# A graph-attention layer on one core: the feed-forward tail placed in other turns of TensorE, and two VectorE operands in PSUM

## What was changed

In front of a tile's stage 0, TensorE now does the output projection of the tile before (it stood in stage 2) and the first half of `down` (it stood behind the V sums of stage 0). Single rows of `down` and `up`, or `turn_att`, go ahead of the last V pair of stages 0, 2 and 1. In stages 0 to 2 `turn_sum` follows both halves of `sum_d`. ScalarE copies each tile's q to PSUM in the last group of the tile before, and writes a second set of exponents to PSUM; VectorE reads both there. The output projection shares the bank of the turns, and both halves of `up` share one bank. Left out of the diff are the names of the semaphores and the set-up of three registers.

```diff
@@ -204,15 +204,16 @@
         qkv_ps = bank[3:6]
         scT_ps, sc_ps = bank[0][:, 0:2 * P], bank[0][:, 2 * P:2 * P + 2 * SH]
         vT_ps, acc_ps = bank[1], bank[7]
-        wo_ps, y_ps = bank[3], bank[4]
-        h_ps = bank[5:7]
+        wo_ps, y_ps, h_ps = turn_ps, bank[3], bank[4]
+        q_ps = bank[5]
+        prv_ps = bank[6][:, 0:SH].rearrange("p (s h) -> p s h", s=SUB)
 
...
@@ -645,10 +647,17 @@
                 act.wait_ge(S["acc_ready"], groups)
                 act.copy(vT_sb, vT_ps[:, :]).then_inc(S["vT_sb_ready"], 1)
 
+            def take_q(u):
+
+                act.wait_ge(S["q_loaded"], u * 16 + 16)
+                act.copy(q_ps[:, :], row_q[:, bass.ds(act.snap(q_at, min_val=0, max_val=C), C)]).then_inc(S["q_ready"], 1)
+                act.reg_mov(q_at, act.snap(act.snap(q_at) * -1 + C))
+
             def exponents():
 
                 act.wait_ge(S["sc_ready"], now)
-                act.activation(pr[:, 0:GROUP + 1, :], sc[:, :, :], ACT.Exp).then_inc(S["p_ready"], 1)
+                act.activation(pr[:, 0:GROUP + 1, :], sc[:, :, :], ACT.Exp)
+                act.activation(prv_ps, sc[:, 3:3 + SUB, :], ACT.Exp).then_inc(S["p_ready"], 1)
                 act.drain()
 
             def weigh(pair, reg, freed, t=None, first=False):
@@ -684,7 +693,7 @@
                     act.wait_ge(S["y_done"], k)
                 act.wait_ge(H_DONE[a], k)
                 for c in range(HT // 2):
-                    ps = h_ps[a][:, c * P:(c + 1) * P]
+                    ps = h_ps[:, c * P:(c + 1) * P]
                     half_b = b1_half[:, a * HT // 2 + c:a * HT // 2 + c + 1]
                     act.activation(hT[:, a * HID // 2 + c * P:a * HID // 2 + (c + 1) * P], ps, ACT.Identity, bias=half_b, scale=0.5)
                     last = act.activation(ps, ps, ACT.Tanh, bias=half_b, scale=0.5)
@@ -698,6 +707,12 @@
                             turn_z2(act.snap(older))
                         act.nop()
                 take_scT()
+                if i is not None:
+                    act.reg_sub(left, left, 1)
+                    with act.If(act.snap(left) < 2):
+                        with act.If(t < NT - 1):
+                            take_q(t + 1)
+                        act.nop()
                 if i is None:
                     with act.If(t > 0):
                         weigh(3, was, groups)
@@ -722,8 +737,10 @@
                 act.reg_mov(was, at)
                 act.reg_mov(at, act.snap(act.snap(act.snap(at) + HALF) % (RING * HALF)))
 
+            take_q(0)
             with tiles(act) as t:
                 act.reg_mov(count, load_count(act, t))
+                act.reg_mov(left, count)
                 body(t, None)
                 with act.Fori(1, act.snap(count, min_val=3, max_val=NBLK)) as i:
                     body(t, i)
@@ -920,14 +937,13 @@
 
             def products():
 
-                q = row_q[:, bass.ds(dve.snap(q_at, min_val=0, max_val=C), C)]
                 kv_in = slots(at)
                 dve.wait_ge(S["scT_ready"], groups)
                 for pair in range(PAIRS):
                     of = slice(2 * pair, 2 * pair + 2)
                     dve.wait_ge(LANDED[pair], now)
                     last = dve.tensor_tensor(prods[:, of, :], kv_in[:, of, 0:C],
-                                             q.unsqueeze(1).broadcast_to([P, 2, C]), ALU.mult)
+                                             q_ps[:, :].unsqueeze(1).broadcast_to([P, 2, C]), ALU.mult)
                     if pair % 2:
                         last.then_inc(PRODS[pair // 2], 1)
 
@@ -939,7 +955,7 @@
                     dve.wait_ge(SUMMED[s // 2], groups)
                     dve.tensor_tensor(vw[:, s:s + 2, :].rearrange("p s (h d) -> p s h d", h=HEADS),
                                       kv_in[:, s:s + 2, C:2 * C].rearrange("p s (h d) -> p s h d", h=HEADS),
-                                      pr[:, s + 1:s + 3, :].unsqueeze(3).broadcast_to([P, 2, HEADS, D]),
+                                      prv_ps[:, s - 2:s, :].unsqueeze(3).broadcast_to([P, 2, HEADS, D]),
                                       ALU.mult).then_inc(V_READY[s // 2], 1)
 
             def scale():
@@ -984,7 +1000,7 @@
 
                 of = slice(a * HID // 2, (a + 1) * HID // 2)
                 dve.wait_ge(H_ACT[a], k)
-                dve.scalar_tensor_tensor(hT[:, of], h_ps[a][:, :], 1.0, hT[:, of], ALU.add, ALU.mult).then_inc(H_READY[a], 1)
+                dve.scalar_tensor_tensor(hT[:, of], h_ps[:, :], 1.0, hT[:, of], ALU.add, ALU.mult).then_inc(H_READY[a], 1)
 
             def summed(reg):
                 return s_all[:, bass.ds(dve.snap(reg, min_val=0, max_val=C), C)]
@@ -1037,7 +1053,7 @@
 
             def body(t, stage):
                 if stage == 0:
-                    hold(S["q_loaded"], t * 16 + 16)
+                    hold(S["q_ready"], t + 1)
                 products()
                 if stage == 0:
                     with dve.If(t > 0):
@@ -1294,73 +1311,92 @@
                     last = pe.transpose(turn_ps[:, c * P:(c + 1) * P], z2n[:, c * P:(c + 1) * P], ident[:, :])
                 last.then_inc(S["z2_turned"], 1)
 
-            def up(k, a):
-
-                if a == 0:
+            def up(k, a, rows=range(HT // 2)):
+
+                if a == 0 and rows[0] == 0:
                     pe.wait_ge(S["z2_sb"], k)
-                for m in range(a * HT // 2, (a + 1) * HT // 2):
+                if a == 1 and rows[0] == 0:
+                    pe.wait_ge(H_READY[0], k)
+                for m in (a * HT // 2 + row for row in rows):
                     for c in range(KT):
-                        last = pe.matmul(h_ps[m // 4][:, (m % 4) * P:(m % 4 + 1) * P], W1_sb[:, c, m * P:(m + 1) * P],
+                        last = pe.matmul(h_ps[:, (m % 4) * P:(m % 4 + 1) * P], W1_sb[:, c, m * P:(m + 1) * P],
                                          z2T[:, c * P:(c + 1) * P], start=c == 0, stop=c == KT - 1)
-                last.then_inc(H_DONE[a], 1)
-
-            def down(k, a):
-
-                pe.wait_ge(H_READY[a], k)
+                if rows[-1] == HT // 2 - 1:
+                    last.then_inc(H_DONE[a], 1)
+
+            def down(k, a, rows=range(HT // 2)):
+
+                if rows[0] == 0:
+                    pe.wait_ge(H_READY[a], k)
                 if a == 0:
                     pe.wait_ge(S["y_taken"], k)
-                for m in range(a * HT // 2, (a + 1) * HT // 2):
+                for m in (a * HT // 2 + row for row in rows):
                     last = pe.matmul(y_ps[:, :], hT[:, m * P:(m + 1) * P], W2_sb[:, m, :], start=m == 0, stop=m == HT - 1)
-                if a == 1:
+                if a == 1 and rows[-1] == HT // 2 - 1:
                     last.then_inc(S["y_done"], 1)
 
             def body(t, stage):
+                if stage == 0:
+                    with pe.If(t > 1):
+                        pe.reg_add(projected, projected, 1)
+                        out_proj(pe.snap(projected))
+                        with pe.If(t > 2):
+                            pe.reg_add(oldest, oldest, 1)
+                            down(pe.snap(oldest), 0)
+                    pe.nop()
                 if stage == 1:
                     with pe.If(t > 1):
                         pe.reg_add(older, older, 1)
                         turn_z2(pe.snap(older))
                     pe.nop()
                 sum_d(0)
+                if stage < 3:
+                    sum_d(1)
                 if stage == 0:
                     with pe.If(t > 0):
                         turn_sum()
-                    sum_d(1)
                     turn_scores()
                     with pe.If(t > 0):
                         sum_v(0)
                         sum_v(1)
                         sum_v(2)
+                        with pe.If(t > 2):
+                            down(pe.snap(oldest), 1, range(1))
                         sum_v(3)
-                        with pe.If(t > 2):
-                            pe.reg_add(oldest, oldest, 1)
-                            down(pe.snap(oldest), 0)
                     with pe.If(t > 2):
-                        down(pe.snap(oldest), 1)
+                        down(pe.snap(oldest), 1, range(1, HT // 2))
                     pe.nop()
-                else:
-                    if stage == 1:
-                        with pe.If(t > 0):
-                            turn_sum()
-                    else:
-                        turn_sum(stage == 2)
-                    sum_d(1)
+                if stage == 1:
+                    with pe.If(t > 0):
+                        turn_sum()
                     turn_scores()
                     sum_v(0)
                     sum_v(1)
                     sum_v(2)
+                    with pe.If(t > 0):
+                        turn_att(t)
                     sum_v(3)
-                if stage == 1:
                     with pe.If(t > 1):
                         up(pe.snap(older), 0)
+                    pe.nop()
```

(32 more changed lines are left out.)

## What the kernel has to compute

```python
# x (4096, 512), 131072 edges src -> dst (dst sorted), 8 heads of D = 64, HID = 1024
z = _ln(x, ln1_g, ln1_b)
q, k, v = ((z @ W + b).reshape(L, H, D) for W, b in ((Wq, bq), (Wk, bk), (Wv, bv)))
scores = einsum('ehd,ehd->eh', q[row], k[col]) * D ** -0.5 + edge_attr_8
p = exp(scores - segment_max(scores, row)[row])
alpha = p / segment_sum(p, row)[row]
out = segment_sum(alpha[:, :, None] * v[col], row)
x1 = x + out.reshape(L, C) @ Wo + bo
y = x1 + silu(_ln(x1, ln2_g, ln2_b) @ W1 + b1) @ W2 + b2
return layernorm(x + y)          # row = src, col = dst, as the call passes them
```

## Where the time went without the edit

| quantity | value |
|---|---|
| time, median of 3 | 3926.87 us (3922.55 to 3929.72) |
| profiled execution: time, span | 3917.42 us, 3915.7 us |
| busy: PE, DVE, ACT, POOL | 3023.7, 2742.1, 1743.2, 2638.1 us |
| mean granted TensorE clock | 0.862 |
| PE idle before L1245 (`sum_d`), from 1700 to 3900 us | 211.0 us |
| PE idle before L1263 (`sum_v`), same stretch | 73.8 us |
| PE idle before L1253 (`turn_scores`), same stretch | 63.7 us |

### One profiled run, no edit

The page is one execution under the profiler, slowest core; times in us unless marked ns, Lnnn a source line. Parts: engine busy times, 40 slices in busy tenths (PEclk is TensorE's granted clock), DMA queues, the critical chain, the costliest instruction groups (busy, mean ns, idle before and its releaser), DMA issues.

```text
span 3915.7 us, 82087 instructions
## 1 busy us (share of the span) xinstructions
PE 3023.7 (77%) x18783; PEld 2332.0 (60%) x18783; DVE 2742.1 (70%) x6413; ACT 1743.2 (45%) x6426; POOL 2638.1 (67%) x2550
## 2 busy tenths in 40 slices
PE   4477777777767776476788878888888888888888
PEld 3344444444444443466677767777777676767775
DVE  9877767777776776455667767767767676766765
ACT  0011211121121111355666666766666666667664
POOL 0077777777777777676777777777766666666660
PEclk9987777777776777788999999998999999999999
DMA  6032322332233223766778787778687877777770
GB/s 257 34 85 73 86 75 74 77 86 76 75 85 79 69 75 88 265 235 230 236 270 276 245 279 271 269 264 284 221 278 250 272 250 265 250 255 265 241 251 30
DMA packets 273795, 719.21 MB, mean 184 GB/s; under 512 B 83219, under 2 KB 83411, under 8 KB 273510
## 3 DMA queue, kind: packets, MB, share of 16 engines
q0 software_dynamic: 211776, 585.54, 45.3%
q1 hardware_dynamic: 61990, 133.38, 11.3%
HBM read 717.02 MB, written 72.96 MB: 202 GB/s over the span
## 4 chain that ended last, share of the span: by engine, by line
PE 30%; POOL 19%; issue 18%; DVE 9%; DMA 8%; ACT 6%; DVEq 6%; ACTq 2%; POOLq 1%; SPq 0%; PEld 0%; PEldq 0%
POOL records L385 15%; PE bank L1245 11%; DMA records<-region_c,pos_i 7%; ACT region_c L667 6%; PE bank L1303 5%; PE bank L1313 5%; POOL region_a L498 3%; DVEq L235 3%; PE bank L1288 2%; PE bank L1263 2%; DVE region_c L929 2%; DVE region_c L779 2%; PE bank L1273 1%; DVE region_c L878 1%; ACTq L667 1%
## 5 line engine op out<-in xcount | busy, mean ns | idle before, releaser
L498 POOL DMA_INDIRECT region_a<-kv,cols x1160 | 1349.0, 1163 | 513.2 <-issue 433.1
L385 POOL DMA_INDIRECT records<-region_c,pos_i x1024 | 1035.3, 1011 | 527.8 <-issue 513.5
L667 ACT ACTIVATE region_c<-region_a,pr 128x64 f32 x4640 | 1154.9, 336 | 33.3 <-issue 33.3
L929 DVE TENSOR_TENSOR region_c<-region_a,region_c 128x1024 f32 x580 | 674.7, 1220 | 341.9 <-issue 217.2
L1245 PE MATMUL bank<-ident,region_c 128*128 128x128 f32 x4640 | 650.6, 300 | 280.5 <-DVE region_c L929 280.3
L1245 PEld LDWEIGHTS bank<-ident,region_c 128*128 128x128 f32 x4640 | 617.5, 199 | 310.1 <-issue 291.6
L1263 PE MATMUL bank<-ident,region_c 128*128 128x128 f32 x4640 | 568.2, 276 | 77.0 <-ACT region_c L667 77.0
L1263 PEld LDWEIGHTS bank<-ident,region_c 128*128 128x128 f32 x4640 | 515.9, 143 | 110.8 <-ACT region_c L667 110.8
L1189 PE MATMUL bank<-region_c 64*128 64x64 f32 x2048 | 340.5, 333 | 203.8 <-issue 185.5
L1189 PEld LDWEIGHTS bank<-region_c 64*128 64x128 f32 x2048 | 321.8, 244 | 291.0 <-issue 263.8
L597 ACT COPY region_c<-region_a 128x64 f32 x128 | 32.3, 253 | 1003.2 <-DMA records<-region_c,pos_i 1003.2
(11 more groups left out here) (160 smaller groups left out, 3288.6 us busy)
## 6 DMA issues: line engine op xcount, KB each, us to landing
region_a<-srcT SPq DMA_DIRECT2D x128, 256.0 KB, 3.5
region_a<-kv,cols POOLq DMA_INDIRECT x1160, 5.8
region_a<-hiT SPq DMA_DIRECT2D x128, 128.0 KB, 3.7
x_rows<-region_c SPq DMA_DIRECT2D x32, 512.0 KB
records<-region_c,pos_i POOLq DMA_INDIRECT x1024
kv<-region_a SPq DMA_DIRECT2D x32, 512.0 KB
records<-region_c SPq DMA_DIRECT2D x32, 480.0 KB, 14.8
region_a<-in_x_dram SPq DMA_DIRECT2D x32, 256.0 KB, 4.1
```

Source lines behind the costliest of these rows:

```text
L385: pool.indirect_dma_start(records, bass.IndirectOffsetOnAxis(ap=pos_i[j % 2][:, s:s + 1], axis=0), rec_w[j % 2][:, s, :], None).then_inc(S ...
L498: pool.indirect_dma_start(KV[r][:, s, :], None, kv, bass.IndirectOffsetOnAxis(ap=cols[r][:, s:s + 1], axis=0), bounds_check=L - 1, oob_is_ ...
L667: last = act.activation(vw[:, s, of], v_part[:, s, C + hd * D:C + (hd + 1) * D], ACT.Copy, scale=pr[:, s + 1, hd:hd + 1])
L929: last = dve.tensor_tensor(prods[:, of, :], kv_in[:, of, 0:C], q.unsqueeze(1).broadcast_to([P, 2, C]), ALU.mult)
```

## Forecast, written ahead of the run

TensorE was taken to bound the attention part inside a tile, VectorE the boundary between tiles. Paying 6 us against 3 to 4 back lost 2 to 3 us in about 30 tiles: 3960 us forecast, 3850 to 4040.

## On the chip

The kernel now needs 4.1% more time.

The changed kernel takes 4080.55 us (median of 8 runs, 4075.39 to 4090.4) against 3923.31 us of before: ratio 1.0407, 95% interval 1.0391 to 1.0422, so 157 us slower. The profiled execution took 4077.76 us (span 4076.0), with a mean granted TensorE clock of 0.855 (the granted clock is the share of full speed that TensorE was given).

What follows compares the result with a forecast made beforehand.

Steps and rivals of the forecast that it cites:

- the read would undo the move: Before a tile's first scores: TensorE reads the count first, about 3.4 us, so nearly all 7.1 us moved delay these scores.
- The net loss of a tile: Per tile: 6 us paid against 3 to 4 us of 9 coming back, so 2 to 3 us lost in about 30 tiles.
- The delay itself: At the boundary between tiles: the first group's scores start some 6 us later, ScalarE's copy of q included.
- VectorE would take most of the return: First and third group: VectorE's serial chain of about 12 us against 9 left to TensorE, so 3 to 4 us return.
- PSUM operands change little: VectorE's reads of q and weights from PSUM: little change, since its operations with a PSUM operand take as long.
- The other side, about 3840 us: TensorE stays the bound in the first three groups and the count costs little: about 3 us gained per tile; faster 0.36.

## Review

### Why the direction was right and the size wrong

**Main cause.** The output projection and the first half of `down`, about 7.1 us of matmuls, were moved ahead of a tile's first scores to fill TensorE's wait there, but they were put behind TensorE's own read of the tile's group count. The gap moved in front of them: 123.6 us idle before 30 projections. In the gap that was traced the read's two loads took 4.1 of 4.98 us. With the read behind the two pieces and nothing else changed, the kernel took 3920.95 us instead of 4080.55: 160 of the 190 us that the move cost. Putting the pieces back where they stood, in the third and the first of a tile's groups, gave 3890.62 us.

**That the read would undo the move was right.** The prediction said that TensorE reads the count first, like VectorE, and that nearly all of the 7.1 us of moved work would then delay the first scores. The trace shows just this: VectorE's products of a tile's first group began 10.6 us before TensorE turned to them.

**The net loss of a tile was mis-sized; this is the step that failed.** The prediction set 6 us of delay against 3 to 4 us that come back: 2 to 3 us lost in each of about 30 tiles. That makes 60 to 90 us, or 3987 to 4017 us; the 3960 us that it named does not follow from its own sum, and the measured time lies above both. Measured over tiles of four groups, the loss was 6.4 us a tile (63.71 to 70.12).

The delay itself came near, in part by luck: the stretch from the last V pair to the next tile's scores grew by 6.62 us, from 6.45 to 13.07. In these tiles the read cost 2.9 us of idle time where 3.4 was estimated, and the moved work covered a wait for VectorE of 5.4 us where 4.59 was counted, but the two pieces took 9.1 us, not the 6.9 that they take with the read behind them.

What the sum put at nothing is what idle time does to TensorE's clock. In the traced boundary it was granted at 0.63 during the projection behind the gap, whose matmuls took 871 ns on average instead of 592, 65 us over 256 of them. (123.6 + 65.4 = 189 us, against the 160 that the moved read gave back.) The same stands behind two waits that the removed work uncovered: the scores of the second group and of the last one took 5.3 and 5.4 us of TensorE's time where they took 3.9, and their first halves were granted 0.59 and 0.58, against the full clock before. In the kernel before, the first group's scores alone paid this, 5.9 us; they now take 3.8. On balance that is some 3 us a tile, an estimate from these means, and most of what the forecast lacks; no run tests it for the two waits alone.

Taken by place, the largest term that the prediction left out is the last group: up to its last V pair it grew from 8.48 to 10.81 us. Some 1.6 us of these 2.33 are the slower scores, and 0.7 us is that the last V pair waits 1.24 us for ScalarE, which now also copies q and writes the second exponents, where it waited 0.54.

**That VectorE would take most of the return was right.** The three front groups were to give back 3 to 4 of the 9 us taken off TensorE there. They gave 2.5: the first 3.26 and the third 0.14 us shorter, the second 0.85 longer. The projection and `down` had covered VectorE's serial chain of scaling, softmax, norm and products, put at 12 us against 9 left to TensorE; without them TensorE waits 2.73 us in front of the second group and 4.29 us in front of the fourth. The later turn of the sum is part of that chain: with it back between the two halves of the scores the kernel took 4037.87 us, 43 less. Even with the read out of the way the move only breaks even with the kernel before, and stays 30 us above the kernel with the pieces put back.

**That PSUM operands change little was wrong in one place.** VectorE's products indeed take as long (1220 ns, then 1215). But GpSimd's gathers in the early tiles fell from 1196 to 997 ns, and VectorE's wait for them with them. These tiles, in which hardly any of the tail runs, ended 27 us sooner. With TensorE's old order and the rest of the change the kernel took 3898.91 us, 23 below before. So the loss of the later tiles is larger than the 157 us of the total.

**The other side, about 3840 us, did not come for the reason given.** It needed a cheap read and TensorE as the bound. The read left 4.1 us of idle time a tile, and TensorE's wait for VectorE's products hardly changed, 211 us before and 205 after. A read made free was not enough: the kernel with the read behind the pieces took 3920.95 us.

### What to carry to other kernels

Work moved into a wait fills it only if it is issued ahead of whatever its own engine waits for there; look at what else that engine's instruction stream does at the spot, above all blocking register reads, and put the work first, so that the read runs while issued matmuls drain. Work that is taken out of a stage uncovers the chain of the next engine behind it: compare what is left on TensorE with VectorE's serial chain before counting the moved time as gained, and take the price of matmuls that will stand behind a new wait from rows that stand behind one (871 ns here, not 592). When a change has two halves, time each alone: here one gained 23 us and the other hid it.

### What the runs showed of the hardware

A read of a register from memory left TensorE idle for 2.7 to 7.5 us where nothing was issued ahead of it (its two loads took 1.0 to 4.6 and 0.7 to 2.7 us), and cost nothing visible behind 6.9 us of issued matmuls. The Trainium skill, "TensorE: Matmul & The Clock Gate", section "Architectural detail: the array is 16× 32×32, not 1× 128×128", gives TensorE a queue of 64 instructions; the trace agrees in so far as the 16 matmuls of the two pieces, issued ahead of the read, ran without a gap from 2825.31 to 2832.42 us while the read was made (2825.78 to 2828.53).

Idle time of 4.96 us at a boundary was followed by matmuls at a granted clock of 0.63 for 5.5 us, so that the wait was paid once more by a half, 2.2 us on average (871 less 592 ns, eight times). In the kernel with the read behind the pieces, which has no such idle time, the same matmuls had the full clock and took 601 ns.

GpSimd's indirect gathers took 1196 ns in the early tiles while VectorE read both operands of its products from SBUF, and 994 to 997 ns in the same stretch of all kernels where one came from PSUM. Before, the gathers that met one of VectorE's products or weightings took 1445 ns on average and the others 995; with one operand in PSUM it was 1001 and 997. The Trainium skill, "SBUF — State Buffer", section "Who interferes with whom", says that a VectorE instruction with two SBUF inputs contends with a GpSimd instruction that reads SBUF, and one with at most one such input, outside the two-port modes, does not. The trace agrees, if a gather, which reads its column numbers from SBUF, counts as such an instruction: 450 ns more for a gather that met one. VectorE's own side showed no cost: 1220 and 1215 ns.
